# Router with standing weights in column groups, and routing weights broadcast through DRAM

## The edit

The router's matmuls change sides: the gate weights, padded to 32 columns, stand in the array, once in each of four groups of 32 columns, and the rows of the four blocks of 128 tokens move through them. The gates come out with experts on the partitions, in 128 partitions x 128 columns of a bank. VectorE transposes them within blocks of 32x32, routes as before, and writes the weights three times (the value, the value again, and the part that fp32r rounding leaves), padded to 32 slots, and transposes them back into `w_t`. From there one DMA stores them in DRAM, and six DMAs a batch, two for each of three buffers, read them back broadcast to all partitions. VectorE's multiply of a routed unit reads this SBUF copy in place of the PSUM bank. The four transposes of `w_tok`, the six widening matmuls, `sel` and its copy, and the three copies of the turned weights into `w_rows` are gone; ScalarE makes `w_rows` with one 128x128 copy. The bias rows of the down projection have one block for each block of tokens.

```diff
-ROUTE_STEPS, ROUTE_EXP = 13, 3
+ROUTE_STEPS, ROUTE_EXP = 17, 4
+SLOTS = 32
...
+        w_dram = nc.dram_tensor("w_scratch", (BATCH, P, P), F32, kind="Internal").ap()
...
-        w_g = sb("w_g", [P, DC, P])
+        w_g = sb("w_g", [P, DC, SLOTS])
...
+        w_b = [view(at, 2 * SEQ).rearrange("p (e q) -> p e q", e=2) for at in (4096, 5120, 13312)]
...
-        w_tok = sb("w_tok", [P, TT, EXPERTS])
+        w_tok = sb("w_tok", [P, TT, SLOTS])
+        w_tok_hi = sb("w_tok_hi", [P, TT, ROUTED], F32R)
+        w_t = k_rope[:, P:2 * P]
...
+            def weights_out(b):
+                kept = sp.snap(16 * b + 16)
+                sp.wait_ge(route_step, sp.snap(ROUTE_STEPS * b + ROUTE_STEPS))
+                sp.dma_start(w_dram[b], w_t).then_inc(w_stored, 16)
+                sp.wait_ge(w_stored, kept)
+
+            def weights_in(b, k):
+                rows = w_dram[b].rearrange("(t s) q -> s t q", t=TT)[2 * k:2 * k + 2]
+                for e in range(2):
+                    sp.dma_start(w_b[k][:, e].rearrange("p (t q) -> p t q", t=TT),
+                                 rows[e:e + 1].to_broadcast([P, TT, P])).then_inc(w_loaded[k], 16)
...
                 if more:
+                    nb, made = sp.snap(b + 1), [sp.snap(b * (UNITS // 2) + k + 2) for k in range(3)]
+                    weights_out(nb)
+                    for k in range(3):
+                        for s in h_set:
+                            sp.wait_ge(s, made[k])
+                        weights_in(nb, k)
...
-                for q in range(TT):
-                    for d in range(DC):
-                        mm = pe.matmul(dst[:, q * P:(q + 1) * P], y_raw[:, d, q * P:(q + 1) * P],
-                                       w_g[:, d], start=(d == 0), stop=(d == DC - 1))
+                for d in range(DC):
+                    for q in range(TT):
+                        mm = pe.matmul(dst[SLOTS * q:SLOTS * q + SLOTS, 0:P], w_g[:, d], y_raw[:, d, q * P:(q + 1) * P],
+                                       start=(d == 0), stop=(d == DC - 1))
...
-                        pe.matmul(dst, w_rows[:, cols], b_rows, start=(q % 2 == 0), stop=False)
+                        pe.matmul(dst, w_rows, b_rows[:, q], start=(q % 2 == 0), stop=False)
...
-                def weights_turned():
-                    pe.wait_ge(route_step, pe.snap(ROUTE_STEPS * b + ROUTE_STEPS))
-                    for q in range(TT):
-                        mm = pe.transpose(bank[4][0:EXPERTS, q * P:(q + 1) * P], w_tok[:, q], ident[:])
-                    mm.then_inc(w_turned, 1)
...
-                        pe.matmul(bank[4 + e % 2][:], sel[:, e], w_rows, start=True, stop=True)\
-                          .then_inc(widened[e % 2], 1)
...
-                    act.copy(w_rows[0:EXPERTS], bank[4][0:EXPERTS, :]).then_inc(w_hi_set, 1)
-                    act.copy(w_rows[64:64 + EXPERTS], bank[4][0:EXPERTS, :]).then_inc(w_hi_set, 1)
+                def weights_high():
+                    act.wait_ge(route_step, act.snap(ROUTE_STEPS * b + ROUTE_STEPS))
+                    act.copy(w_rows, w_t).then_inc(w_rows_set, 1)
...
-                then(dve.tensor_tensor(gate[:], src[:].rearrange("p (t e) -> p t e", t=TT)[:, :, 0:EXPERTS],
+                then(dve.transpose(gate_t.rearrange("p t s -> p (t s)"), src[:, 0:P]))
+                then(dve.tensor_tensor(gate[:], gate_t[:, :, 0:EXPERTS],
...
-                then(dve.tensor_tensor(w_tok[:, :, 0:ROUTED], picked[:, :, 0:ROUTED],
-                                       inv_total[:].rearrange("p (t a) -> p t a", a=1).to_broadcast([P, TT, ROUTED]),
-                                       ALU.mult))
+                twice = w_tok[:].rearrange("p t (a e) -> p t a e", e=EXPERTS)
+                for a in range(2):
+                    op = dve.tensor_tensor(twice[:, :, a, 0:ROUTED], picked[:, :, 0:ROUTED],
+                                           inv_total[:].rearrange("p (t a) -> p t a", a=1).to_broadcast([P, TT, ROUTED]),
+                                           ALU.mult)
+                then(op)
+                then(dve.tensor_copy(w_tok_hi[:], twice[:, :, 0, 0:ROUTED]))
+                then(dve.tensor_tensor(twice[:, :, 2, 0:ROUTED], twice[:, :, 0, 0:ROUTED], w_tok_hi[:].bitcast(F32),
+                                       ALU.subtract))
+
+                if not isinstance(b, int) or b > 0:
+                    dve.wait_ge(w_stored, dve.snap(16 * b))
+                    dve.wait_ge(w_rows_set, dve.snap(b))
+                then(dve.transpose(w_t, w_tok[:].rearrange("p t s -> p (t s)")))
...
-                    dve.wait_ge(widened[u % 2], at_e[u // 2])
-                    dve.tensor_tensor(hidden[:, u % 2], bank[4 + u % 2][:], hidden[:, u % 2], ALU.mult)\
+                    e = u - SHARED
+                    dve.wait_ge(w_loaded[e // 2], dve.snap(32 * b + 32))
+                    dve.tensor_tensor(hidden[:, u % 2], w_b[e // 2][:, e % 2], hidden[:, u % 2], ALU.mult)\
                        .then_inc(h_set[u % 2], 1)
```

More of the change, by code:

```diff
@@ L137, in program @@
         y_tok, y_res = x_t[:].rearrange("p c s -> p (c s)").rearrange("p (t d) -> p t d", t=TT), x_b
-        sel = q_hi[:].rearrange("p a c m -> p (a c m)")[:, 0:ROUTED * P].rearrange(
-            "p (u m) -> p u m", u=ROUTED)
-        w_rows, b_rows = q_lo[:, 0, 0], q_lo[:, 0, 1, 0:DIM]
+        b_rows = q_lo[:, 0].rearrange("p a m -> p (a m)").rearrange("p (t n) -> p t n", t=TT)
+        w_rows, b_hi = q_lo[:, 1, 0, 0:P], q_lo[:, 1, 1, 0:DIM]
         raw_in = sb("raw_in", [P, DC * 2 * ROUTED * HID])
@@ L150, in program @@
         b_up = sb("b_up", [P, UNITS])
-        b_down = sb("b_down", [EXPERTS, DIM])
-        sel_raw = view(4096, ROUTED * P).rearrange("p (u m) -> p u m", u=ROUTED)
+        b_down = sb("b_down", [P, DIM])
+        b_part = sb("b_part", [P, 2])
+        w_b = [view(at, 2 * SEQ).rearrange("p (e q) -> p e q", e=2) for at in (4096, 5120, 13312)]
         before = sb("before", [P, EXPERTS * EXPERTS])
+        gate_t = k_rope[:, 0:P].rearrange("p (t s) -> p t s", t=TT)
         gate = sb("gate", [P, TT, EXPERTS])
@@ L219, in program @@
         route_step = sem("route_step")
-        odds_set, w_turned, w_hi_set, w_lo_set = (
-            sem("odds_set"), sem("w_turned"), sem("w_hi_set"), sem("w_lo_set"))
+        odds_set, w_rows_set, w_stored = sem("odds_set"), sem("w_rows_set"), sem("w_stored")
+        w_loaded = sems("w_loaded", 3)
+        b_part_set = sem("b_part_set")
         pre = sems("pre", 2)
@@ L227, in program @@
         gated = sems("gated", 2)
-        widened = sems("widened", 2)
         h_set = sems("h_set", 2)
@@ L317, in _ @@
             for dst, src in ((w_g[:], t["w_g"]), (b_g[:], t["b_g"].to_broadcast([P, EXPERTS])),
-                             (b_pre[:], t["b_pre"]), (b_up[:], t["b_up"]), (b_down[:], t["b_down"]),
+                             (b_pre[:], t["b_pre"]), (b_up[:], t["b_up"]), (b_down[:], t["b_down"]), (b_part[:], t["b_part"]),
                              (before[:], t["before"].to_broadcast([P, EXPERTS * EXPERTS]))):
@@ L385, in _ @@
             sp.wait_ge(pt_set[0], 1024 * BATCH)
-            sp.dma_start(sel_raw, t["sel"]).then_inc(fw_late_loaded, 16)
             sp.wait_ge(y_turned, 1)
@@ L390, in _ @@
             sp.dma_start(raw_out, t["w_out"]).then_inc(fw_late_loaded, 16)
+            def weights_out(b):
[8 more added lines that the diff above has]
+                                 rows[e:e + 1].to_broadcast([P, TT, P])).then_inc(w_loaded[k], 16)
+            weights_out(0)
+            sp.wait_ge(pv, BATCH * PAIRS + 2)
+            for k in range(3):
+                weights_in(0, k)
             sp.wait_ge(z_set, BATCH + 1)
@@ L631, in _ @@
                 values_of(items[6], kt)
-            pe.wait_ge(small_loaded, 16 * 6)
+            pe.wait_ge(small_loaded, 16 * 7)
             route(0, bank[4])
@@ L647, in down_unit @@
                 if u == 0:
+                    pe.wait_ge(w_rows_set, pe.snap(b + 1))
                     for i in range(TT):
@@ L664, in ff_batch @@
                 before_b = None if first else pe.snap(b - 1)
-                def weights_turned():
-                    pe.wait_ge(route_step, pe.snap(ROUTE_STEPS * b + ROUTE_STEPS))
-                    for q in range(TT):
-                        mm = pe.transpose(bank[4][0:EXPERTS, q * P:(q + 1) * P], w_tok[:, q], ident[:])
-                    mm.then_inc(w_turned, 1)
-                if not first:
-                    pe.wait_ge(h_set[0], at[0])
-                    weights_turned()
                 pe.wait_ge(y_hi_set, b1)
@@ L704, in ff_batch @@
                             turn(pe.snap(b + 1))
-                            if first:
-                                weights_turned()
                         if not first:
@@ L717, in ff_batch @@
                         route(pe.snap(b + 1), bank[5])
[L718 to L728, removed]
-                        pe.matmul(bank[4 + e % 2][:], sel[:, e], w_rows, start=True, stop=True)\
```

(41 more changed lines are left out.)

## The computation

```python
gate = xf @ Wg + bg                                  # (tokens, 8)
vals, ids = jax.lax.top_k(gate, n)                   # n = 6 routed experts
masked = jnp.full_like(gate, -jnp.inf).at[rows, ids].set(vals)
probs = jax.nn.softmax(masked, axis=-1)
routed_mask = (ids[:, :, None] == jnp.arange(n)).any(axis=1)
w = probs[:, :n] * routed_mask                       # routing weights
g = jnp.einsum('td,ndh->tnh', xf, Wgate) + bgate
u = jnp.einsum('td,ndh->tnh', xf, Wup) + bup
h = jax.nn.silu(g) * u
eo = jnp.einsum('tnh,nhd->tnd', h, Wdown) + bdown
routed_out = jnp.einsum('tnd,tn->td', eo, w)
share = jax.nn.silu(xf @ Ws_up + bs_up) @ Ws_down + bs_down
return (routed_out + share).reshape(b, s, d)
x = _layernorm(x + feed_forward(x), axis=-1)
```

## Where the time went without the edit

| what | us |
|---|---|
| median of three runs | 1238.86 (1236.03 to 1239.19) |
| time of the profiled execution | 1235.86 |
| its span | 1234.1 |
| TensorE busy in the span | 1157.4 (94%) |
| VectorE busy | 1004.4 (81%) |
| ScalarE busy | 702.1 (57%) |
| GpSimd busy | 671.3 (54%) |

### Profiler output for the unedited kernel

How to read it: one execution, slowest core, us unless ns; L and a number is a source line. 1 busy time by engine, 2 the same in 40 slices (tenths; PEclk the granted TensorE clock), 3 DMA queues, 4 the chain that set the end, 5 groups by cost and what they waited for, 6 DMA issues and landing times.

```text
span 1234.1 us, 18862 instructions
## 1 busy us (share of the span) xinstructions
PE 1157.4 (94%) x5680; PEld 790.6 (64%) x5680; DVE 1004.4 (81%) x1369; ACT 702.1 (57%) x1607; POOL 671.3 (54%) x503
## 2 busy tenths in 40 slices
PE   7899999999999999999999999999949999999995
PEld 4656565566556556655655665565537888888884
DVE  3798999899898989989898998999826766677764
ACT  3566566566656666666666666666624554544451
POOL 2356555665656566565656656565704444444454
PEclk8999999999999999999999999999979999999998
DMA  9378788788878778887887888788870111111011
GB/s 336 74 179 192 172 201 194 183 201 197 209 180 204 192 184 201 201 205 186 200 195 183 200 200 206 188 185 196 210 185 18 52 52 43 42 51 51 17 35 35
DMA packets 109118, 192.35 MB, mean 156 GB/s; under 512 B 30104, under 2 KB 67744, under 8 KB 108576
## 3 DMA queue, kind: packets, MB, share of 16 engines
q1 hardware_dynamic: 106800, 186.00, 61.3%
q10 hardware_dynamic: 2288, 5.99, 1.8%
HBM read 44.06 MB, written 9.44 MB: 43 GB/s over the span
## 4 chain that ended last, share of the span: by engine, by line
PE 41%; SPq 29%; DVE 11%; DMA 7%; issue 6%; ACT 4%; POOL 2%; ACTq 0%; POOLq 0%; DVEq 0%
SPq L332 25%; PE u_bank L488 8%; DMA arena<-arena 5%; PE s_bank L638 4%; DVE arena L1041 4%; PE s_bank L639 4%; PE s_bank L640 4%; PE q_bank L458 3%; PE s_bank L526 3%; PE s_bank L527 2%; PE s_bank L528 2%; DVE neg_max L1094 2%; SPq L339 2%; PE z_bank L657 1%; PE z_bank L655 1%
## 5 line engine op out<-in xcount | busy, mean ns | idle before, releaser
L843 ACT ACTIVATE arena<-s_bank,neg_max 128x512 f32<-128x512 f32 x512 | 347.3, 684 | 201.5 <-DVE neg_max L1094 196.1
L1094 DVE TENSOR_REDUCE neg_max<-s_bank 128x2 f32<-128x1024 f32 x256 | 307.0, 1199 | 45.3 <-PE s_bank L528 44.0
L1041 DVE STREAM_TRANSPOSE arena<-arena 128x1024 f32<-128x1024 f32 x256 | 315.5, 1233 | 4.5 <-DMA arena<-arena 3.9
L1328 POOL TENSOR_TENSOR q_lo<-roped,q_hi 128x512 fp32r<-128x512 f32 x128 | 167.5, 1308 | 194.1 <-ACT q_hi L786 194.1
L488 PE MATMUL u_bank<-arena,v_lat 128*64 128x512 f32 x1024 | 249.6, 609 | 24.0 <-DMA arena<-arena 23.6
L526 PE MATMUL s_bank<-k_split,q_hi 128*128 128x512 f32 x512 | 215.6, 421 | 5.2 <-POOL q_lo L1328 2.7
L528 PE MATMUL s_bank<-k_split,q_lo 128*128 128x512 f32 x512 | 201.7, 394 | 0.0
L527 PE MATMUL s_bank<-k_split,q_hi 128*128 128x512 f32 x512 | 201.4, 393 | 0.0
L1387 POOL TENSOR_TENSOR u_lo<-arena,u_hi 128x512 fp32r<-128x512 f32 x64 | 87.4, 1369 | 165.5 <-ACT u_hi L921 165.5
L488 PEld LDWEIGHTS u_bank<-arena,v_lat 128*64 128x64 f32 x1024 | 62.7, 137 | 146.5 <-issue 110.8
L526 PEld LDWEIGHTS s_bank<-k_split,q_hi 128*128 128x128 f32 x512 | 96.5, 188 | 75.3 <-POOL q_lo L1328 36.3
(11 more groups left out here) (152 smaller groups left out, 2105.3 us busy)
## 6 DMA issues: line engine op xcount, KB each, us to landing
arena<-arena SPq DMA_DIRECT2D x1024, 128.0 KB, 2.4
inv_b<-inv_scratch SPq DMA_DIRECT2D x128, 128.0 KB, 3.4
x_t<-in_xT SPq DMA_DIRECT2D x8, 512.0 KB, 5.3
x_b<-in_x SPq DMA_DIRECT2D x8, 512.0 KB, 5.9
k_split<-k_split ACTq DMA_DIRECT2D x16, 256.0 KB, 4.9
x_scratch<-z SPq DMA_DIRECT2D x8, 512.0 KB, 3.9
x_t<-x_scratch SPq DMA_DIRECT2D x8, 512.0 KB, 3.8
x_b<-x_scratch SPq DMA_DIRECT2D x8, 512.0 KB, 3.2
```

What stands on the lines that cost most here:

```text
L843: e = act.activation(probs[:, k % 2, m * SEQ:(m + 1) * SEQ], s_bank[k % 2][:, m], ACT.Exp, bias=neg_max[:, S.buf, j:j + 1], accum_out=sums ...
L1041: dve.transpose(rows[:, k // 2, 8 * (k % 2):8 * (k % 2) + 8], probs[:, k % 2].rearrange("p (a g c) -> p a g c", a=8, g=4)).then_inc(turned ...
L1094: dve.tensor_reduce(neg_max[:, S.buf, 2 * k:2 * k + 2], s_bank[k % 2][:], AX.X, ALU.max, negate=True).then_inc(rowmax[k], 1)
L1328: pool.tensor_tensor(q_lo[:, Q.buf, h], roped[:, h], q_hi[:, Q.buf, h].bitcast(F32), ALU.subtract)\
```

## On the chip

Change in run time: +0.53%.

The changed kernel takes 1247.26 us (median of six, 1244.81 to 1250.97), the kernel before in the same series 1239.72 us (six, 1236.03 to 1242.22). The ratio is 1.0053, with a 95% interval of 1.0029 to 1.0078: slower by about 7.5 us, where 9 us less was forecast.

A forecast was written before the change was run, and what follows sets the result against it. TensorE was taken to bound the feed-forward; net savings of about 1.0 us in each of six middle batches, 2.0 in the last and about 1 in the first gave 9 us, so 1230.0 us, range 1220.0 to 1240.0.

The forecast's parts named there:

- The work removed from TensorE: Feed-forward, per batch: four weight transposes and six widening matmuls save 2.0 us; overlapping router column groups up to 1.4 us more.
- VectorE's longer routing: Ahead of unit 2's up-product: added operations cost about 1.1 us against 0.63 us of slack, making VectorE about 0.6 us late.
- What lies outside that stretch: TensorE's batch outside the stretch up to unit 2's up-product: four widenings and the transposes save 1.5 us.
- The clock: TensorE in the feed-forward: taken as busy 34.77 of 35 us at full clock, with no term for a fall.
- The strongest way to the slower side: VectorE's expert multiply, two SBUF operands beside GpSimd: routing steps and multiplies stretch by 1 us, giving 1246 us; slower 0.12.
- The DRAM round trip hides: Weights' store and reload through DRAM: costs no time, as the weights are made nearly a batch ahead.

## Afterwards

### Why the prediction was wrong

The main cause: the change cuts TensorE's work by 3.35 us a batch, but two chains of other engines don't let a batch become shorter. One is VectorE's routing, which the change makes 1.17 us longer; its end holds up TensorE ahead of the second product of unit 4. The other makes the low part of the next batch's rows; it holds up TensorE at the start of the next batch. So the cut becomes two pauses of TensorE in each batch, 2.08 and 0.94 us of idle time, and a batch without a fall of the clock takes 36.63 us against 36.47 before. Behind the longer pause TensorE's granted clock falls to its lower level in four batches of six, and each fall costs 1.55 us. With both pauses filled by matmuls whose result nobody reads the changed kernel took 1239.4 us, against 1246.5 us for the changed kernel beside it and 1239.7 us for the kernel before. So the expected gain was gone in the chains, and by these times the loss hangs on the idle pauses and the clock behind them.

The lengths of the feed-forward in single profiled executions say the same of most of the loss, but not of all. From the second router to the end it is 295.8 us before and 303.7 us after; with the longer pause filled it was 297.5, with both filled 298.6. That is 6.2 and 5.1 us of 7.9 given back.

Point by point:

- *The work removed from TensorE: right, the router at the good end.* Forecast were 2.0 us, and up to 1.4 us more if the router's column groups overlap. The six widening matmuls are 1.4 us, the transposes of the weights 0.74 us with the pauses around them, and the router went from 1.81 us until the next matmul to 0.57 us. Its sixteen passes of 128 columns are now 36 ns apart. Matmuls of 512 columns at full clock start every 0.23 us, which is 57 ns for 128 columns (an estimate), so passes must overlap. This agrees with the Trainium skill, "TensorEngine Tiling (Array Packing)", Key Properties, which says that tiles operate independently and can load and multiply in parallel.
- *VectorE's longer routing: right.* Forecast was 1.1 us more ahead of the up-product of unit 2, against 0.63 us of slack; measured were 1.17 us (6.86 to 8.03). From the router's start to the second product of unit 4 TensorE takes 11.67 us where it took 11.09, 0.58 us more, although it has 1.7 us less to do in between. Put alone into the kernel before, the five added operations made a batch 37.1 us instead of 36.47, and the kernel 1244.8 us against 1240.6.
- *What lies outside that stretch, four widenings and the transposes, is gained whole, 1.5 us: this step failed.* Of a middle batch the part outside went only from 25.38 to 24.96 us, 0.42 us less. Three of the four widenings paid (0.7 us), but the widening of unit 7 and the four transposes did not, and TensorE starts some 0.1 us slower behind each new pause. The transposes stood ahead of TensorE's wait for the low part of the next rows, and hid it. The kernel before shows it: VectorE ends `k_split` at 1111.47 us, and TensorE, just done with the transposes, goes on at 1111.57.

```profile
1110.24 1.23 DVE L1152 TENSOR_TENSOR k_split<-roped,k_split 128x1024 fp32r<-128x1024 f32 x1 [0.25 <-ACT k_split L905]
```

```profile
1107.48 0.39 PE L640 MATMUL s_bank<-k_split,wq_split 128*128 128x512 f32 x1
...
1110.83 0.60 PE L669 MATMUL q_bank<-ident,w_tok 128*8 128x128 f32 x4
1111.57 0.47 PE L638 MATMUL s_bank<-k_split,q_hi 128*128 128x512 f32 x1
```

  The same place in the changed kernel:

```profile
1076.67 0.40 PE L667 MATMUL s_bank<-k_split,wq_split 128*128 128x512 f32 x1
...
1080.89 0.49 PE L665 MATMUL s_bank<-k_split,q_hi 128*128 128x512 f32 x1 [0.94 <-DVE k_split L1152]
```

  The chain runs from unit 7's product through ScalarE (half, tanh, the high part of the rows) and VectorE. From the last product of unit 7 to the first of the next batch it was 4.09 us before and 4.22 after, with 0.97 us less for TensorE to do. Taking the widenings and transposes alone from the kernel before gained 0.95 us a batch (36.47 to 35.5) of 2.1 and left a wait of 0.94 us in that place. With 0.58 us more inside the routing's stretch and 0.42 us less outside it, the changed kernel's middle batch comes out at 36.63 us, where 35.5 was forecast.
- *The clock: put at nothing in the sum.* It was taken to stay at full, as it was in the feed-forward before, where TensorE idled 0.2 us of 35. With pauses of 2.1 and 0.9 us in each batch it fell in three of the five lengths between routers in the middle, in the one shown from 1061.6 to 1065.1 us, and matmuls of 512 columns then started every 0.43 us in place of 0.23. With the longer pause filled, or cut to 0.4 us by moving part of the routing, no fall came behind it in any batch. In the profiled execution after, the loss of 7.9 us in the feed-forward is 1.8 us between the second router and the third, with two falls behind waits of 2.11 and 3.15 us; 1.7 to 1.8 us in each of three batches with a fall; 0.2 in each of two without; and 0.6 from the last router to the end, where the last fall (0.94 and 0.72 in the windows from 1170 to 1180 us) outweighs what the last batches have less to do. Six falls at 1.55 us are 9.3 us, more than the 7.9 lost (an estimate: the first two weren't measured by themselves).
- *The strongest way to the slower side: right in its time of 1246 us, wrong in its way, so the agreement is luck.* It was the multiply with two SBUF operands beside GpSimd. That multiply did stretch, from 0.69 to 1.07 us on average. This agrees with the Trainium skill, "GPSIMD Engine Reference", Specifications, which states that GpSimd shares its SBUF interfaces with VectorE when VectorE has two SBUF inputs. But the multiply comes behind the operation that TensorE waits for. Reading a PSUM bank instead brought it back to 0.69 us, left both waits as they were, and the kernel was no faster (1251 us; why it was slower than the changed kernel was not settled).
- *The DRAM round trip hides: right.* Without the store and the broadcasts after the first batch the kernel took 1246.4 us, and both waits stayed.

Moving the last seven operations of the routing, 1.87 us, behind the up-product took the long wait from 2.1 to 0.4 us and kept the clock up in the middle batches, but the kernel still took 1243.2 us (ratio 1.0030, interval 1.0011 to 1.0048): a batch was 36.46 us, now with a wait of 1.4 us for GpSimd. So the changed kernel has two more limits of almost the same length behind each other: 36.63 us with VectorE's routing, 36.46 with GpSimd's normalisation and low parts.

What stays open: with only the longer pause filled no fall came in the middle batches, yet the timed median was 1245.6 us; with both filled it was 1239.4. Falls behind the short pause don't explain it, as far as the profiles go: the profiled execution of the first took 1245.6 us too, without such a fall, and in the kernel before without widenings and transposes the same pause of 0.94 us brought none. What is left of the loss in that execution lies mostly ahead of the second router (945.85 us, against 938.33 before), where the fills do nothing; whether this is scatter was not settled. From the first router to the second it was 31.4 to 31.9 us in four of the seven profiled executions with the change, and 29.7 to 30.1 us in the other three and in all three without; this too was not taken apart. Nor was the first batch's wait for the rows' low part, with 3.43 us between two starts against 2.20 before.

### What to carry to other kernels

An engine that is 99% busy is not thereby the only limit: before work is taken from it, look at each of its semaphore waits for how long ahead the other engine was done; where that is less than what is removed, only the difference is gained. Look there too at work that stands just ahead of a wait and fills it. And a saving on TensorE that becomes an idle pause can cost more than it was worth, by the clock: first shorten the chain that TensorE would wait for, then take the work away.

### What the runs showed of the hardware

- The granted clock fell behind pauses of 2.5 us between two matmuls' starts (2.08 us of them counted as idle) in some batches and not in others with the same pause and the same work on both sides: four times of six in each of two profiled executions of the changed kernel. It is no fixed price but one that comes in a part of the cases, each time 1.55 us. Behind waits of 0.35 us, and of 0.94 us where they were the only ones, there was no fall in any middle batch.
- TensorE kept busy with useless matmuls is faster here: twelve of them a batch, 2.8 us, took 7.1 us off the median.
- In the routing one small operation on VectorE takes the delay of GpSimd's work. Before it was the product of the odds (1.32 us, in other batches 0.19), after the comparison with the rank, which reads only one tensor (1.10 us, in other batches 0.18). Each of them ended 0.03 to 0.05 us after GpSimd's low part of unit 1 did. The lines of GpSimd, before and after:

```profile
1088.71 1.29 POOL L1387 TENSOR_TENSOR u_lo<-arena,u_hi 128x512 fp32r<-128x512 f32 x1 [4.96 <-ACT u_hi L921]
```

```profile
1094.44 1.30 POOL L1397 TENSOR_TENSOR u_lo<-arena,u_hi 128x512 fp32r<-128x512 f32 x1 [4.83 <-ACT u_hi L923]
```
